# A pre-norm transformer layer on eight cores: sums of the second norm added up on VectorE in f32, and a wait of the second product split by column

## The chip, the cores and the metric

One Trainium2 chip, all 8 cores. Each core computes one of the 8 sequences of the batch (2048 positions by 2048 features) with all weights; the cores exchange nothing. The metric is the device time of the slowest core, in microseconds (us).

## The reference

```python
x = x + attention(layernorm(x), wq, bq, wk, bk, wv, bv, wo, bo)
x = x + ffn(layernorm(x), proj1, proj1_bias, proj2, proj2_bias)

def layernorm(x, eps=1e-5):
    m = mean(x); v = var(x)
    return (x - m) / sqrt(v + eps)

def ffn(x):
    h = gelu(x @ proj1.T + proj1_bias)      # 2048 -> 8192
    return h @ proj2.T + proj2_bias         # 8192 -> 2048
```

Attention has 16 query heads and 4 key heads of 128 features. The change lies in the sums that the second layernorm needs, and in the start of the product with proj2.

## The kernel before

Everything is held feature-major: a tile has 128 features on its partitions and positions along its free dimension. So a layernorm's mean and mean square are sums over partitions and over 16 chunks of 128 features, and TensorE makes them with a matrix of ones. The second part of the kernel works on half of the positions at a time (TH = 1024), first half 0, then half 1. Its stages are these.

**Wo stage** (32 tiles, n = 0 to 31, 16 for each half). For tile n TensorE multiplies one 128 x 2048 tile of wo with the attention output in 32 matmuls of 512 columns (L1102) into psD, which has two buffers (n % 2). VectorE then adds bias and residual (`residual`, L1160) into row n and casts the row to bf16 (L1167, into xb0 for half 0 and xb1 for half 1). ScalarE squares the row into sq2 (L1127), two buffers. Rows of half 0 stay in r1acc; rows of half 1 live in r1b, three buffers: SP loads the row's input into r1b (L1149), VectorE adds, ScalarE's queue stores the row to r1T (L1130), and SP may load the row three later when that store has landed. TensorE may begin tile n when the residual of tile n - 2 is done.

**The sums** (`sums`, L1076 and L1079). After tile n TensorE adds one chunk, that of row n - 2 (in half 1 n - 3), to the running sums: four matmuls of 512 columns with the bf16 ones, two for the row into psS2 and two for the square into psSS2, accumulated in PSUM over 16 chunks. The last three chunks follow the first three tiles of the next stage. ScalarE squares row n when the sums of row n - 2 are out of the way (r_sums), since sq2 has two buffers.

**The norm.** When the 16 chunks of a half are summed, ScalarE and VectorE make the scale and the shift in turn (`norm2_scale`, `norm2_var`, `norm2_shift`; five instructions through one f32 buffer t22), and VectorE applies them to the 16 chunks with a multiply and an add each (`norm2`, L1038 and L1040). For half 0 this lies in VectorE's order between the residuals of half 1, two chunks to a tile; for half 1 inside the first block of the feed-forward.

**The feed-forward** runs 8 blocks, b = 0 to 7, four for each half. A block has 16 tiles of the first product (32 matmuls each, L1206, into psD), each followed by a Gelu on ScalarE (L1244) that writes one 128 x 1024 column of hblk, and then 16 tiles of the second product (32 matmuls each, L1226, into psS2 or psSS2), each followed by an addition on VectorE (L1269, or L1260 in a half's last block). Ahead of a block's second product TensorE waits for all 16 Gelus: `t.wait_ge(h_gelu, (b + 1) * HB)`.

**The weights** come through a ring of NR = 6 buffers w_bf of 128 x 2048 bf16, filled by transfers from POOL's queue (L291) in the order of use; a transfer starts when the tile that used the buffer before has been multiplied. POOL's queue also had two waits (xb_cast, x_sq) ahead of the fifth ring tile, as buffers 4 and 5 shared their place with a staging buffer of the first norm.

The names `psS`, `psSS` in the trace stand for psS2 and psSS2 here, `sq` for sq2, `xb` for xb0 and xb1, `t` for t22.

Of the kernel before, what the change touches and what calls it, by code (L numbers as in the profile page):

```python
# [37 lines left out]
RING = 6  # L38
LAG = 3

NR = 6

NX = 4
KB = 1024
# [2 lines left out]
def build_nc():  # L47
# [29 lines left out]
    def sem(name):  # L77
        return es.enter_context(nc.semaphore(name))
# [3 lines left out]
    def at(name, rows, cols, dt, off):  # L82
        return nc.alloc_sbuf_tensor_at(name, [rows, cols], dt, offset=base + off)


    ident = at("ident_s", 128, 128, BF16, 0)
    ones128 = at("ones128", 128, 128, BF16, 256)
    b1f = at("b1f", 128, NHC, F32, 1792)
    cos_s = at("cos_s", 128, H, F32, 2048)
    ssin_s = at("ssin_s", 128, H, F32, 2112)  # L90
# [32 lines left out]
    def q_at(h, t0):  # L123
# [36 lines left out]
          for i in range(2)]  # L160
# [6 lines left out]
           for i in range(3)]  # L167
    sq2 = [at(f"sq2{i}", 128, TH, BF16, LO + 36 * KB + 2 * KB * i)
           for i in range(2)]
    t22 = at("t22", 128, TH, F32, LO + 36 * KB)  # L170
    ab2 = at("ab2", 128, TH, BF16, LO + 40 * KB)
    bma2 = at("bma2", 128, TH, BF16, LO + 42 * KB)
    xb0 = at("xb0", 128, NC_ * TH, BF16, LO + 44 * KB)
# [1 line left out]
    with es, nc.Block() as block:  # L175
# [91 lines left out]

        @block.gpsimd
        def _(g):
            g.memset(ones128[:], 1.0).then_inc(consts_pool)  # L270

            g.memset(v1r[:, :, :, 128:129], 1.0).then_inc(v_ones)

            g.wait_ge(xb_cast, 2)
            for w in range(NW):
                if w == W_V + 4:
                    g.wait_ge(consts_in, 16 * 11)
                    g.tensor_copy(ident[:], identf[:]).then_inc(consts_pool)
                if w == W_Q + 4:

                    g.wait_ge(xb_cast, 16)
                    g.wait_ge(x_sq, 16)
                if w >= W_Q + NR:
                    ring_free(g, w - W_Q - NR)
                if w < KVH:
                    done = wk_in[w]
                elif W_V <= w < W_V + 4:
                    done = wv_in[w - W_V]
                else:
                    done = w_in[ring(w) % NR]  # L290
                g.dma_start(out=tile(w), in_=tile_rows(w)).then_inc(done, 16)  # L291
# [723 lines left out]
        rb_cast = sem("rb_cast")  # L1015
        r_sq = sem("r_sq")
        r_sums = sem("r_sums")
        r1_st = [sem(f"r1_st{i}") for i in range(3)]
        ln2_dve = sem("ln2_dve")
        ln2_act = sem("ln2_act")  # L1020
# [4 lines left out]
        o_st = [sem(f"o_st{i}") for i in range(3)]  # L1025
        r1_in = sem("r1_in")
        NWO = 2 * NC_

        def norm2_rows(hf):
            return xb0 if hf == 0 else xb1  # L1030
# [10 lines left out]

        def norm2_var(v, hf):
            v.wait_ge(ln2_act, 3 * hf + 1)
            v.scalar_tensor_tensor(out=t22[:], in0=psSS2[:], scalar=1.0 / C,
                                   in1=t22[:], op0=ALU.mult, op1=ALU.subtract
                                   ).then_inc(ln2_dve)

        def norm2_shift(v, hf):
# [3 lines left out]
                                   ).then_inc(ln2_dve)  # L1052

        def norm2_scale(a, hf):
            a.wait_ge(r_sums, (hf + 1) * NC_)
            if hf == 1:

                a.wait_ge(xn2_done, NC_)
            a.activation(t22[:], psS2[:], AF.Square,
                         scale=f32(1.0 / C)).then_inc(ln2_act)  # L1060
            a.wait_ge(ln2_dve, 2 * hf + 1)
            a.activation(t22[:], t22[:], AF.Ln, bias=f32(EPS)).then_inc(ln2_act)
            a.wait_ge(ln2_act, 3 * hf + 2)
            a.activation(ab2[:], t22[:], AF.Exp,
                         scale=f32(-0.5)).then_inc(ln2_act)

        def sums(t, m):
            hf, i = divmod(m, NC_)
            t.wait_ge(rb_cast, m + 1)
            t.wait_ge(r_sq, m + 1)  # L1070
            if m == NC_:
                t.wait_ge(ln2_dve, 2)
            rows = norm2_rows(hf)
            for ns in range(2):
                sl = slice(ns * 512, (ns + 1) * 512)
                t.matmul(psS2[:, sl], ones128[:],  # L1076
                         rows[:, i * TH + ns * 512:i * TH + (ns + 1) * 512],
                         start=(i == 0), stop=(i == NC_ - 1))
                last = t.matmul(psSS2[:, sl], ones128[:], sq2[m % 2][:, sl],  # L1079
                                start=(i == 0), stop=(i == NC_ - 1))  # L1080
            last.then_inc(r_sums)

        psX.close()
# [6 lines left out]
        @block.tensor  # L1090
        def _(t):
            t.wait_ge(att_out, NU)
            for n in range(NWO):
                hf, i = divmod(n, NC_)
                w = W_O + n
                tile_in(t, w)
                if n >= 2:
                    t.wait_ge(r1_sum, n - 1)
                for c in range(NC_):
                    for ns in range(2):  # L1100
                        o = q_at(c, hf * TH + ns * 512)
                        last = t.matmul(  # L1102
                            psD[n % 2][:, ns * 512:(ns + 1) * 512],
                            tile(w)[:, c * 128:(c + 1) * 128],
                            attfm[:, o:o + 512],
                            start=(c == 0), stop=(c == NC_ - 1))
                last.then_inc(wo_mm)
                if 2 <= n < NC_ + 2:
                    sums(t, n - 2)
                if n >= NC_ + 3:  # L1110
                    sums(t, n - 3)

        def r1_rows(n):
            hf, i = divmod(n, NC_)
# [2 lines left out]
        @block.scalar  # L1117
        def _(a):
            for n in range(NWO):
                hf, i = divmod(n, NC_)  # L1120
                if n >= 2:
                    a.wait_ge(r_sums, n - 1)
                if n == NC_:
                    norm2_scale(a, 0)
                    a.wait_ge(ln2_act, 3)
                a.wait_ge(r1_sum, n + 1)
                a.activation(sq2[n % 2][:], r1_rows(n),  # L1127
                             AF.Square).then_inc(r_sq)
                if hf == 1:
                    a.dma_start(out=r1T[i * 128:(i + 1) * 128, :],  # L1130
                                in_=r1b[i % 3][:]).then_inc(r1_st[i % 3], 16)

        @block.sync
        def _(sync):

            sync.wait_ge(q_mm, NU - PRE)
            for i in range(NC_):
                sync.dma_start(out=r1acc[:, i * TH:(i + 1) * TH],
                            in_=xT[i * 128:(i + 1) * 128, 0:TH]
                            ).then_inc(x0_in[i], 16)  # L1140


            sync.wait_ge(onT_mm, NU)
            for k in range(NC_):
                if k >= 3:
                    sync.wait_ge(r1_st[k % 3], 16 * (k // 3))
                    sync.wait_ge(r_sq, NC_ + k - 2)
                    sync.wait_ge(rb_cast, NC_ + k - 2)
                sync.dma_start(out=r1b[k % 3][:],  # L1149
                            in_=xT[k * 128:(k + 1) * 128, TH:T]  # L1150
                            ).then_inc(x1_in[k % 3], 16)

        def residual(v, n):
            hf, i = divmod(n, NC_)
# [15 lines left out]
        @block.vector  # L1170
        def _(v):
            for n in range(NWO + 2):
                if n >= 2:
                    residual(v, n - 2)
                if n == NC_ + 3:
                    norm2_var(v, 0)
                    norm2_shift(v, 0)
                if NC_ + 4 <= n < NC_ + 12:
                    norm2(v, 0, 2 * (n - NC_ - 4))
                    norm2(v, 0, 2 * (n - NC_ - 4) + 1)  # L1180


        psh = psD
# [7 lines left out]
        def _(t):  # L1191
            for hf in range(2):
                t.wait_ge(xn2_done, (hf + 1) * NC_)
                for hb in range(NHB):
                    b = hf * NHB + hb
                    for hc in range(HB):
                        n = b * HB + hc
                        w = W_F + 32 * b + hc
                        tile_in(t, w)
                        if n >= 2:  # L1200
                            t.wait_ge(h_gelu, n - 1)
                        else:
                            t.wait_ge(r1_sum, NWO - 1 + n)
                        for c in range(NC_):
                            for ns in range(2):
                                last = t.matmul(  # L1206
                                    psh[n % 2][:, ns * 512:(ns + 1) * 512],
                                    tile(w)[:, c * 128:(c + 1) * 128],
                                    xn2_cols(hf, c, ns),
                                    start=(c == 0), stop=(c == NC_ - 1))  # L1210
                        last.then_inc(h_mm)
                        if n < 3:
                            sums(t, NWO - 3 + n)
                    t.wait_ge(h_gelu, (b + 1) * HB)
                    if b == 0:
                        t.wait_ge(ln2_dve, 4)
                    for i in range(NC_):
# [167 lines left out]
```

## Time and profile before

| what | us |
|---|---|
| median of 3 runs | 3025.89 (3023.58 to 3048.29) |
| the profiled execution | 3024.89 |
| its span, slowest core | 3023.3 |
| other cores' spans | 3017.0 to 3023.2 |
| TensorE busy | 2897.0 |
| VectorE busy | 767.5 |
| ScalarE busy | 831.7 |

The profile is of one execution, on its slowest core; the span runs from the first to the last instruction, and the execution takes 1.6 us more than its span. The stages by the chain of waits: first norm, keys and values to about 270 us, attention to 986, the Wo stage to 1234, the feed-forward to 3018. A matmul's listed duration holds its way through the array, so that listed durations overlap; what a matmul costs in a run of them is the distance from one start to the next.

### The profile page before, as it was taken

The numbers are of one execution on the slowest core, as the hardware profiler recorded it, in microseconds if no ns is written. First come the engines' busy times: TensorE is split into PE (matmuls) and PEld (weight loads), VectorE is DVE, ScalarE is ACT, GpSimd is POOL, SyncE is SP. The second block draws the span as 40 slices with busy tenths as digits, with TensorE's granted clock in tenths as the row PEclk, the third lists the DMA queues.
The fourth block names the chain that finished last, engine by engine and source line by source line (L and its number), as shares of the span: only waits on it lengthen the run. The fifth ranks groups of instructions, "written<-read, shape, count | busy, mean of one in ns | idle before, by whom it ended". The sixth has DMA issues, their size and how long they took to land.

```text
span 3023.3 us, 41281 instructions; the slowest of 8 cores (3017.0 to 3023.3 us)
## 1 busy us (share of the span) xinstructions
PE 2897.0 (96%) x16464; PEld 1433.0 (47%) x16464; DVE 767.5 (25%) x1298; ACT 831.7 (28%) x772; POOL 167.4 (6%) x319
## 2 busy tenths in 40 slices
PE   2799999999999999999999999999999999999999
PEld 0245666666666444444444444444444444444444
DVE  2343656555554225301001001001001001001001
ACT  1436777777778111210110110110110110100100
POOL 1000000000000000000000000000000000000000
PEclk7899999999999999999999999999999999999999
DMA  8300000000004448644444444459644444444454
GB/s 200 109 17 15 14 10 16 8 16 16 8 16 120 78 80 194 136 76 76 76 73 77 77 77 77 77 94 227 125 77 77 77 74 76 76 75 77 77 99 124
DMA packets 62824, 233.83 MB, mean 77 GB/s; under 512 B 7984, under 2 KB 8240, under 8 KB 60592
## 3 DMA queue, kind: packets, MB, share of 16 engines
q0 software_dynamic: 44928, 163.60, 32.6%
q1 hardware_dynamic: 13824, 58.73, 5.9%
q10 hardware_dynamic: 3888, 8.86, 0.8%
q8 instruction: 139, 2.28, 0.3%
q14 instruction: 45, 0.37, 0.0%
HBM read 369.57 MB, written 25.17 MB: 131 GB/s over the span
## 4 chain that ended last, share of the span: by engine, by line
PE 92%; DVE 3%; ACT 2%; DMA 2%; issue 2%; ACTq 0%; DVEq 0%
PE psD L1206 29%; PE psS L1226 15%; PE psSS L1226 15%; PE psD L1102 7%; PE pv L849 7%; PE sc L810 7%; PE psQ L827 6%; PE psk L471 2%; PE psvt L485 2%; DMA b2f<-b_fm 2%; ACT pr L915 1%; DVE pr L929 1%; PE psN L370 1%; PE psT L866 1%; PE psSS L1079 0%
## 5 line engine op out<-in xcount | busy, mean ns | idle before, releaser
L1206 PE MATMUL psD<-xb,w_bf 128*128 128x512 bf16 x4096 | 885.8, 379 | 0.0
L1206 PEld LDWEIGHTS psD<-xb,w_bf 128*128 128x128 bf16 x4096 | 400.8, 98 | 483.3
L1244 ACT ACTIVATE hblk<-psD,b1f 128x1024 bf16<-128x1024 f32 x128 | 142.6, 1114 | 1512.7 <-PE psD L1206 1512.7
L1226 PE MATMUL psS<-hblk,w_bf 128*128 128x512 bf16 x2048 | 452.4, 379 | 12.6 <-ACT hblk L1244 12.6
L1226 PE MATMUL psSS<-hblk,w_bf 128*128 128x512 bf16 x2048 | 452.5, 379 | 0.0
L849 PE MATMUL pv<-v,pr 128*128 128x129 bf16 x4096 | 320.4, 220 | 11.7 <-DVE on L963 9.7
L849 PEld LDWEIGHTS pv<-v,pr 128*128 128x128 bf16 x4096 | 271.3, 97 | 125.3 <-issue 24.5
L1226 PEld LDWEIGHTS psS<-hblk,w_bf 128*128 128x128 bf16 x2048 | 199.8, 98 | 256.1 <-issue 16.3
L1226 PEld LDWEIGHTS psSS<-hblk,w_bf 128*128 128x128 bf16 x2048 | 200.4, 98 | 241.6
L915 ACT ACTIVATE pr<-sc,up_b 128x1024 bf16<-128x1024 f32 x256 | 282.2, 1114 | 107.3 <-PE sc L810 107.0
L810 PE MATMUL sc<-qbuf,kbuf 128*128 128x512 bf16 x1024 | 303.9, 378 | 3.6 <-ACT pr L915 2.2
L915 ACT ACTIVATE pr<-sc,low_b 128x1024 bf16<-128x1024 f32 x256 | 278.9, 1113 | 54.9 <-PE sc L810 54.8
L1269 DVE TENSOR_TENSOR r1acc<-psS,r1acc 128x1024 f32<-128x1024 f32 x48 | 58.8, 1224 | 896.4 <-PE psS L1226 896.4
L827 PE MATMUL psQ<-xn,w_bf 128*128 128x512 bf16 x928 | 257.0, 379 | 9.0 <-DVE qbuf L949 9.0
L1102 PE MATMUL psD<-qbuf,w_bf 128*128 128x512 bf16 x1024 | 227.4, 381 | 0.8 <-DVE qbuf L974 0.8
L291 POOL DMA_DIRECT2D w_bf<-p_t x256 | 135.1, 528 | 1655.5 <-PE psD L1206 809.8
L1102 PEld LDWEIGHTS psD<-qbuf,w_bf 128*128 128x128 bf16 x1024 | 100.5, 98 | 122.8 <-issue 3.2
L827 PEld LDWEIGHTS psQ<-xn,w_bf 128*128 128x128 bf16 x928 | 87.9, 98 | 107.2 <-issue 11.0
L1269 DVE TENSOR_TENSOR r1acc<-psSS,r1acc 128x1024 f32<-128x1024 f32 x48 | 58.8, 1225 | 273.0 <-PE psSS L1226 273.0
L929 DVE SCALAR_TENSOR_TENSOR pr<-pr,emask_s 128x512 bf16<-128x512 bf16 x128 | 87.0, 689 | 120.4 <-ACT pr L915 119.9
L471 PE MATMUL psk<-xn,wkbf 128*128 128x512 bf16 x256 | 60.6, 392 | 41.9 <-DVE xn L656 41.9
L1260 DVE SCALAR_TENSOR_TENSOR r1b<-psS,b2f,r1acc 128x1024 f32<-128x1024 f32 x16 | 20.5, 1283 | 314.6 <-PE psS L1226 314.6
(92 smaller groups left out, 1176.0 us busy)
## 6 DMA issues: line engine op xcount, KB each, us to landing
w_bf<-p_t POOLq DMA_DIRECT2D x256, 512.0 KB, 5.5
xst<-x_t SPq DMA_DIRECT2D x16, 1024.0 KB, 7.3
w_bf<-wo_t POOLq DMA_DIRECT2D x32, 512.0 KB, 5.7
outT<-r1b SPq DMA_DIRECT2D x32, 512.0 KB, 9.2
w_bf<-wq_t POOLq DMA_DIRECT2D x16, 512.0 KB, 6.2
r1acc<-xT SPq DMA_DIRECT2D x16, 512.0 KB, 16.4
r1b<-xT SPq DMA_DIRECT2D x16, 512.0 KB, 7.8
r1T<-r1b ACTq DMA_DIRECT2D x16, 512.0 KB, 8.9
```

Of the source, the lines that this page charges most:

```text
L291: g.dma_start(out=tile(w), in_=tile_rows(w)).then_inc(done, 16)
L471: last = t.matmul(psk[n % 2][:], tile(o)[:, c * 128:(c + 1) * 128], xn1[:, x0:x0 + 512], start=(c == 0), stop=(c == NC_ - 1))
L810: last = t.matmul(sc[g % 2][:, jj * 512:(jj + 1) * 512], kbuf[:, o:o + 128], qbuf[:, q:q + 512], start=True, stop=True)
L827: last = t.matmul(psQ[:], tile(q_tile(h))[:, c * 128: (c + 1) * 128], xn1[:, o:o + 512], start=(c == 0), stop=(c == NC_ - 1))
L849: last = t.matmul(pv[half][:, k * 129:(k + 1) * 129], pr[g % RING][:, o:o + 128], v1r[:, 2 * p + jj, kv, :], start=(p == 0 and jj == 0 and ...
L915: a.activation(pr[g % RING][:], sc[g % 2][:], AF.Exp, bias=bias[h % 2][:, qb:qb + 1], scale=f32(SCALE)).then_inc(sc_exp)
L929: v.scalar_tensor_tensor(out=part, in0=part, scalar=1.0 if first_mixed(g) else float(np.e), in1=factors, op0=ALU.mult, op1=ALU.mult).then_ ...
L1102: last = t.matmul(psD[n % 2][:, ns * 512:(ns + 1) * 512], tile(w)[:, c * 128:(c + 1) * 128], attfm[:, o:o + 512], start=(c == 0), stop=(c ...
L1206: last = t.matmul(psh[n % 2][:, ns * 512:(ns + 1) * 512], tile(w)[:, c * 128:(c + 1) * 128], xn2_cols(hf, c, ns), start=(c == 0), stop=(c ...
L1226: last = t.matmul(pso2[n % 2][:, ns * 512:(ns + 1) * 512], tile(w)[:, hc * 128:(hc + 1) * 128], hblk[:, o:o + 512], start=(hc == 0), stop= ...
L1244: a.activation(hblk[:, hc * TH:(hc + 1) * TH], psh[n % 2][:], AF.Gelu, bias=b1f[:, k:k + 1]).then_inc(h_gelu)
L1269: v.tensor_add(r1acc[:, cs], pso2[n % 2][:], r1acc[:, cs]).then_inc(o_acc)
```

## The change

The sums over the 16 chunks leave TensorE. VectorE adds each row to acc_r (`add_row`) and each square to acc_q (`add_square`), both f32 of 128 x 1024, and TensorE multiplies only the two totals of a half with a matrix of f32 ones: four matmuls a half, after tile 17 for half 0, and after the second tile of the feed-forward for half 1. ScalarE's square of row n waits for the addition of square n - 2 in place of the sums; in half 1 it thus no longer waits for a later tile's matmuls. acc_r and acc_q take the place of two ring buffers, so NR goes from 6 to 4, and POOL's two waits for the staging buffer go. t22 becomes two buffers in places that are free by then. The second product's wait for all 16 Gelus becomes one wait for each Gelu, in the first of the block's 16 tiles.

```diff
-NR = 6
+NR = 4
...
+    ones_f = at("ones_f", 128, 128, F32, 1152)
...
-    t22 = at("t22", 128, TH, F32, LO + 36 * KB)
+    acc_r = at("acc_r", 128, TH, F32, LO + 16 * KB)
+    acc_q = at("acc_q", 128, TH, F32, LO + 20 * KB)
+    t22 = [at(f"t22{i}", 128, TH, F32, QB + (28 + 32 * i) * KB)
+           for i in range(2)]
...
+            g.memset(ones_f[:], 1.0)
             g.memset(ones128[:], 1.0).then_inc(consts_pool)
...
-                if w == W_Q + 4:
-
-                    g.wait_ge(xb_cast, 16)
-                    g.wait_ge(x_sq, 16)
...
         def norm2_scale(a, hf):
-            a.wait_ge(r_sums, (hf + 1) * NC_)
+            a.wait_ge(r_sums, hf + 1)
...
-        def sums(t, m):
-            hf, i = divmod(m, NC_)
-            t.wait_ge(rb_cast, m + 1)
-            t.wait_ge(r_sq, m + 1)
-            if m == NC_:
+        def sums(t, hf):
+            t.wait_ge(acc_r_add, (hf + 1) * (NC_ - 1))
+            t.wait_ge(acc_q_add, (hf + 1) * (NC_ - 1))
+            if hf == 1:
                 t.wait_ge(ln2_dve, 2)
-            rows = norm2_rows(hf)
             for ns in range(2):
                 sl = slice(ns * 512, (ns + 1) * 512)
-                t.matmul(psS2[:, sl], ones128[:],
-                         rows[:, i * TH + ns * 512:i * TH + (ns + 1) * 512],
-                         start=(i == 0), stop=(i == NC_ - 1))
-                last = t.matmul(psSS2[:, sl], ones128[:], sq2[m % 2][:, sl],
-                                start=(i == 0), stop=(i == NC_ - 1))
+                t.matmul(psS2[:, sl], ones_f[:], acc_r[:, sl],
+                         start=True, stop=True)
+                last = t.matmul(psSS2[:, sl], ones_f[:], acc_q[:, sl],
+                                start=True, stop=True)
             last.then_inc(r_sums)
...
                 last.then_inc(wo_mm)
-                if 2 <= n < NC_ + 2:
-                    sums(t, n - 2)
-                if n >= NC_ + 3:
-                    sums(t, n - 3)
+                if n == NC_ + 1:
+                    sums(t, 0)
...
                 if n >= 2:
-                    a.wait_ge(r_sums, n - 1)
-                if n == NC_:
-                    norm2_scale(a, 0)
-                    a.wait_ge(ln2_act, 3)
+                    a.wait_ge(acc_q_add, added(n - 2))
                 a.wait_ge(r1_sum, n + 1)
                 a.activation(sq2[n % 2][:], r1_rows(n),
                              AF.Square).then_inc(r_sq)
                 if hf == 1:
                     a.dma_start(out=r1T[i * 128:(i + 1) * 128, :],
                                 in_=r1b[i % 3][:]).then_inc(r1_st[i % 3], 16)
+                if n == NC_ + 1:
+                    norm2_scale(a, 0)
...
                     sync.wait_ge(rb_cast, NC_ + k - 2)
+                    sync.wait_ge(acc_r_add, added(NC_ + k - 3))
...
+        def add_row(v, m):
+            hf, i = divmod(m, NC_)
+            if i == 0:
+                return
+            if i == 1 and hf == 1:
+                v.wait_ge(r_sums, 1)
+            v.wait_ge(r1_sum, m + 1)
+            if i >= 2:
+                v.wait_ge(acc_r_add, added(m - 1))
+            v.tensor_add(acc_r[:], r1_rows(m - 1) if i == 1 else acc_r[:],
+                         r1_rows(m)).then_inc(acc_r_add)
+
+        def add_square(v, m):
+            hf, i = divmod(m, NC_)
+            if i == 0:
+                return
+            v.wait_ge(r_sq, m + 1)
+            if i >= 2:
+                v.wait_ge(acc_q_add, added(m - 1))
+            v.tensor_add(acc_q[:], sq2[(m - 1) % 2][:] if i == 1 else acc_q[:],
+                         sq2[m % 2][:]).then_inc(acc_q_add)
...
                 if n >= 2:
                     residual(v, n - 2)
+                    add_row(v, n - 2)
+                if n >= 3:
+                    add_square(v, n - 3)
...
-                        if n < 3:
-                            sums(t, NWO - 3 + n)
-                    t.wait_ge(h_gelu, (b + 1) * HB)
+                        if n == 1:
+                            sums(t, 1)
...
                         for hc in range(HB):
+                            if i == 0:
+                                t.wait_ge(h_gelu, b * HB + hc + 1)
```

(`added(m)` counts the additions that are done once row m has been added: 15 to a half.)

**TensorE in the Wo stage.** Before, each tile of 32 matmuls is followed by four of the sums; here tiles 16 and 17 of the 32 (ones_44 is the bf16 matrix, w_bf_82 and so on are ring buffers):

```order
L1102 MATMUL psD<-qbuf,w_bf_82 128x512 [waits w_in4,r1_sum]
L1102 MATMUL psD<-qbuf,w_bf_82 128x512 x31
L1076 MATMUL psS<-xb_124,ones_44 128x512 [waits rb_cast,r_sq]
L1079 MATMUL psSS<-sq_119,ones_44 128x512
L1076 MATMUL psS<-xb_124,ones_44 128x512
L1079 MATMUL psSS<-sq_119,ones_44 128x512
```

After the change the two tiles ahead of the sums and the one behind them stand so:

```order
L1111 MATMUL psD<-qbuf,w_bf_79 128x512 x31
L1111 MATMUL psD<-qbuf,w_bf_80 128x512 [waits w_in1,r1_sum]
L1111 MATMUL psD<-qbuf,w_bf_80 128x512 x31
L1086 MATMUL psS<-acc_r,ones_f 128x512 [waits acc_r_add,acc_q_add]
L1088 MATMUL psSS<-acc_q,ones_f 128x512
L1086 MATMUL psS<-acc_r,ones_f 128x512
L1088 MATMUL psSS<-acc_q,ones_f 128x512
L1111 MATMUL psD<-qbuf,w_bf_81 128x512 [waits w_in2,r1_sum]
```

The four matmuls behind every tile are gone; four with f32 operands stand behind tile 17 alone, and four more in the feed-forward.

**VectorE in the Wo stage, half 1.** Before, one tile of the eight in which half 0 is normalized (r1b_116 is the row, xb_76 its bf16 copy, xb_124 the rows of half 0):

```order
L1160 SCALAR_TENSOR_TENSOR r1b_116<-psD,bof,r1b_116 128x1024 [waits wo_mm,x1_in0]
L1167 CAST xb_76<-r1b_116 128x1024 [waits r1_sum]
L1038 TENSOR_TENSOR xb_124<-xb_124,ab_122 128x1024
L1040 TENSOR_TENSOR xb_124<-xb_124,bma_123 128x1024 [waits xn2_half]
L1038 TENSOR_TENSOR xb_124<-xb_124,ab_122 128x1024
L1040 TENSOR_TENSOR xb_124<-xb_124,bma_123 128x1024 [waits xn2_half]
```

After the change the same tile has eight instructions:

```order
L1190 SCALAR_TENSOR_TENSOR r1b_115<-psD,bof,r1b_115 128x1024 [waits wo_mm,x1_in0]
L1197 CAST xb_77<-r1b_115 128x1024 [waits r1_sum]
L1170 TENSOR_TENSOR acc_r<-acc_r,r1b_115 128x1024 [waits r1_sum,acc_r_add]
L1180 TENSOR_TENSOR acc_q<-acc_q,sq_118 128x1024 [waits r_sq,acc_q_add]
L1049 TENSOR_TENSOR xb_126<-xb_126,ab_124 128x1024
L1051 TENSOR_TENSOR xb_126<-xb_126,bma_125 128x1024 [waits xn2_half]
L1049 TENSOR_TENSOR xb_126<-xb_126,ab_124 128x1024
L1051 TENSOR_TENSOR xb_126<-xb_126,bma_125 128x1024 [waits xn2_half]
```

The two additions stand between the cast and the norm's four instructions.

**TensorE at the start of a second product.** Before, the first matmul of the first tile carries the wait for the Gelus:

```order
L1206 MATMUL psD<-xb_124,w_bf_81 128x512 x31
L1226 MATMUL psS<-hblk,w_bf_82 128x512 [waits h_gelu,ln2_dve,w_in4]
L1226 MATMUL psS<-hblk,w_bf_82 128x512 x31
L1226 MATMUL psSS<-hblk,w_bf_83 128x512 [waits w_in5]
L1226 MATMUL psSS<-hblk,w_bf_83 128x512 x31
```

After the change every second matmul of that tile carries one:

```order
L1262 MATMUL psS<-hblk,w_bf_79 128x512 [waits ln2_dve,w_in0,h_gelu]
L1262 MATMUL psS<-hblk,w_bf_79 128x512
L1262 MATMUL psS<-hblk,w_bf_79 128x512 [waits h_gelu]
L1262 MATMUL psS<-hblk,w_bf_79 128x512
L1262 MATMUL psS<-hblk,w_bf_79 128x512 [waits h_gelu]
L1262 MATMUL psS<-hblk,w_bf_79 128x512
```

The first matmul now asks for the block's first Gelu, and only the 31st for the last.

## Rows read from the trace of the kernel before

**Rows 1.** The page: busy time, share of the span and instructions of each engine.
```profile
PE 2897.0 (96%) x16464; PEld 1433.0 (47%) x16464; DVE 767.5 (25%) x1298; ACT 831.7 (28%) x772; POOL 167.4 (6%) x319
```
**Rows 2.** The page: the chain that ended last, by engine.
```profile
PE 92%; DVE 3%; ACT 2%; DMA 2%; issue 2%; ACTq 0%; DVEq 0%
```
**Rows 3.** The chain, 1100 to 1150 us: start, length, what (Wo stage).
```profile
1109.46 0.22 PE psS L1076
1109.68 0.22 PE psSS L1079
...
1110.33 6.91 PE psD L1102 x32
...
1118.10 6.91 PE psD L1102 x32
```
**Rows 4.** Groups of instructions, 980 to 1350 us: busy, mean ns | idle before.
```profile
L1076 PE MATMUL psS<-xb,ones 128*128 128x512 bf16 x64 | 24.3, 379 | 0.0
L1079 PE MATMUL psSS<-sq,ones 128*128 128x512 bf16 x64 | 24.3, 379 | 0.0
```
**Rows 5.** The chain, 1565 to 1600 us, from first to second product.
```profile
1569.72 1.12 ACT hblk L1244
1570.85 0.35 issue
1571.20 7.07 PE psS L1226 x32
1578.26 6.91 PE psSS L1226 x32
```
**Rows 6.** Who waited for whom, whole span: us in total, times, longest.
```profile
PE psS L1226 <- ACT hblk L1244: 12.6, 8, 1.6
```
**Rows 7.** The chain, 960 to 1060 us, two steps of attention.
```profile
964.02 0.46 PE pv L849 x8
964.49 0.43 PE sc L810 x2
```
**Rows 8.** The page: an f32 addition of 128 x 1024 on VectorE.
```profile
L1269 DVE TENSOR_TENSOR r1acc<-psS,r1acc 128x1024 f32<-128x1024 f32 x48 | 58.8, 1224 | 896.4 <-PE psS L1226 896.4
```
**Rows 9.** VectorE in order of time, Wo stage, half 1: start, length, instruction, idle before.
```profile
1143.66 1.28 DVE L1160 SCALAR_TENSOR_TENSOR r1b<-psD,bof,r1b 128x1024 f32<-128x1024 f32 x1 [5.82 <-DMA r1b<-xT]
1145.04 0.69 DVE L1167 CAST xb<-r1b 128x1024 bf16<-128x1024 f32 x1
1145.65 0.69 DVE L1038 TENSOR_TENSOR xb<-xb,ab 128x1024 bf16<-128x1024 bf16 x1
...
1148.45 1.28 DVE L1160 SCALAR_TENSOR_TENSOR r1b<-psD,bof,r1b 128x1024 f32<-128x1024 f32 x1
```
**Rows 10.** ScalarE in order of time, same place.
```profile
1148.46 1.06 ACT L1127 ACTIVATE sq<-r1b 128x1024 bf16<-128x1024 f32 x1 [6.71 <-PE psSS L1079]
1148.48 0.33 ACTq L1130 DMA_DIRECT2D r1T<-r1b  x1
```
**Rows 11.** Transfers, 1110 to 1234 us: KB each, median us from issue to landing.
```profile
r1T<-r1b ACTq DMA_DIRECT2D x15, 512.0 KB, 8.9
r1b<-xT SPq DMA_DIRECT2D x13, 512.0 KB, 8.0
```
**Rows 12.** Transfers, 2016 to 2127 us, columns as in rows 11.
```profile
w_bf<-p_t POOLq DMA_DIRECT2D x16, 512.0 KB, 10.1
outT<-r1b SPq DMA_DIRECT2D x15, 512.0 KB, 10.0
r1acc<-r1T SPq DMA_DIRECT2D x15, 512.0 KB, 10.7
```
**Rows 13.** Stretches: length; busy us of PE, PEld, DVE, ACT, POOL; clock, DMA share, GB/s.
```profile
1109.60:1233.80 124.20, 124.20 (x577) 56.29 (x576) 54.59 (x66) 18.88 (x18) 8.78 (x17) 1.00 0.76 181
...
2016.00:2127.00 111.00, 110.31 (x512) 50.05 (x513) 19.25 (x15) 0.33 (x1) 8.11 (x16) 1.00 0.95 207
```
**Rows 14.** The weight tiles' transfers, 1900 to 2150 us.
```profile
DMA to landing us min/median/max: 5.4/5.8/10.7
```

More of the change, by code:

```diff
@@ L1017, in build_nc @@
         r_sums = sem("r_sums")
+        acc_r_add = sem("acc_r_add")
+        acc_q_add = sem("acc_q_add")
         r1_st = [sem(f"r1_st{i}") for i in range(3)]
@@ L1027, in build_nc, with added @@
         NWO = 2 * NC_
+        def added(m):
+            hf, i = divmod(m, NC_)
+            return hf * (NC_ - 1) + max(i, 1)
         def norm2_rows(hf):
@@ L1043, in norm2_var @@
             v.wait_ge(ln2_act, 3 * hf + 1)
-            v.scalar_tensor_tensor(out=t22[:], in0=psSS2[:], scalar=1.0 / C,
-                                   in1=t22[:], op0=ALU.mult, op1=ALU.subtract
+            v.scalar_tensor_tensor(out=t22[hf][:], in0=psSS2[:], scalar=1.0 / C,
+                                   in1=t22[hf][:], op0=ALU.mult, op1=ALU.subtract
                                    ).then_inc(ln2_dve)
@@ L1054, in norm2_scale @@
         def norm2_scale(a, hf):
-            a.wait_ge(r_sums, (hf + 1) * NC_)
+            a.wait_ge(r_sums, hf + 1)
             if hf == 1:
                 a.wait_ge(xn2_done, NC_)
-            a.activation(t22[:], psS2[:], AF.Square,
+            a.activation(t22[hf][:], psS2[:], AF.Square,
                          scale=f32(1.0 / C)).then_inc(ln2_act)
             a.wait_ge(ln2_dve, 2 * hf + 1)
-            a.activation(t22[:], t22[:], AF.Ln, bias=f32(EPS)).then_inc(ln2_act)
+            a.activation(t22[hf][:], t22[hf][:], AF.Ln, bias=f32(EPS)).then_inc(ln2_act)
             a.wait_ge(ln2_act, 3 * hf + 2)
-            a.activation(ab2[:], t22[:], AF.Exp,
+            a.activation(ab2[:], t22[hf][:], AF.Exp,
                          scale=f32(-0.5)).then_inc(ln2_act)
-        def sums(t, m):
-            hf, i = divmod(m, NC_)
-            t.wait_ge(rb_cast, m + 1)
-            t.wait_ge(r_sq, m + 1)
-            if m == NC_:
+        def sums(t, hf):
+            t.wait_ge(acc_r_add, (hf + 1) * (NC_ - 1))
+            t.wait_ge(acc_q_add, (hf + 1) * (NC_ - 1))
+            if hf == 1:
                 t.wait_ge(ln2_dve, 2)
-            rows = norm2_rows(hf)
             for ns in range(2):
                 sl = slice(ns * 512, (ns + 1) * 512)
-                t.matmul(psS2[:, sl], ones128[:],
-                         rows[:, i * TH + ns * 512:i * TH + (ns + 1) * 512],
-                         start=(i == 0), stop=(i == NC_ - 1))
-                last = t.matmul(psSS2[:, sl], ones128[:], sq2[m % 2][:, sl],
-                                start=(i == 0), stop=(i == NC_ - 1))
+                t.matmul(psS2[:, sl], ones_f[:], acc_r[:, sl],
+                         start=True, stop=True)
+                last = t.matmul(psSS2[:, sl], ones_f[:], acc_q[:, sl],
+                                start=True, stop=True)
             last.then_inc(r_sums)
@@ L1151, in _ @@
                             ).then_inc(x1_in[k % 3], 16)
+        def add_row(v, m):
[10 more added lines that the diff above has]
+        def add_square(v, m):
+            hf, i = divmod(m, NC_)
+            if i == 0:
[5 more added lines that the diff above has]
+                         sq2[m % 2][:]).then_inc(acc_q_add)
         def residual(v, n):
@@ L1180, in _ @@
                     norm2(v, 0, 2 * (n - NC_ - 4) + 1)
+            add_square(v, NWO - 1)
         psh = psD
```

## The prediction

> **What bounds the kernel now.** I read four views, from the whole to the place. The page's busy times say that TensorE works 96% of the span [rows 1], and the page's chain gives it 92% [rows 2]: what leaves TensorE's row of work, or a gap in it, is worth its full length as long as nothing else becomes late. The chain in order of time shows how a Wo tile is spent: 6.91 us of matmuls, then the sums at 0.22 each, and a tile starts every 7.77 us (1110.33 to 1118.10) [rows 3]. There is no gap: the sums had 0.0 idle ahead of them [rows 4], so they are pure TensorE work on the path. The same chain at a second product shows the other place: TensorE is done, a Gelu of 1.12 follows, then 0.35 in which nothing visible is waited for, and the first tile then takes 7.07 in place of 6.91 [rows 5]. The list of waits counts this: 12.6 us in 8 waits, the longest 1.6 [rows 6]. So the path is TensorE's order of work in both stages, and the question is what VectorE, the r1b buffers and the smaller weight ring do to it.
>
> **The change part by part.**
>
> *Sums removed.* The groups count 64 + 64 matmuls, four for each of 32 chunks [rows 4]. One chunk costs 7.77 - 6.91 = 0.86 us [rows 3], so 32 chunks give back 27.5 us. A matmul's listed 379 ns is not its price in a run; the distance between starts, 0.216, is.
>
> *Sums added.* Eight matmuls of 512 columns with f32 operands. The trace has no f32 matmul. From below, each costs what a bf16 one does: 8 x 0.216 = 1.7 us. From above, each costs sixteen times that, and the eight eat all of the 27.5; a cost below nothing is excluded, since TensorE must run them on the path. Between ends a factor of 16 apart I take the middle by ratio, four times the bf16 row: 0.86 each, 6.9 us together. The Trainium skill, "FP8 and Floating Point Precision", TensorE Precision Notes, says that a true f32 product is made in four passes through the array; by that price too the sum would be 6.9, and no run here shows it yet.
>
> *The second product's wait.* A block gives back its wait, 12.6 / 8 = 1.58 [rows 6], and the slower first tile, 7.07 - 6.91 = 0.16 [rows 5]: 1.74, for 8 blocks 13.9 us. The last Gelu is then due at the 31st matmul, 30 x 0.216 = 6.5 us after the tile's start, and comes 1.2 us after it, so its cover is 5 us. What the 15 further waits per block cost when they find their Gelu done is bounded by two rows. In attention, pairs of score matmuls, each pair with a wait of its own, run at 0.43 for two, which is the plain 2 x 0.216 [rows 7]: nothing. At worst each wait empties the engine as the one before did, 0.35 + 0.16 = 0.51 [rows 5], for 128 waits 65.3 us. I take nothing, since the attention row shows just such waits and the Gelus are long done.
>
> *VectorE's additions.* Sixty of f32, 128 x 1024. The nearest row is an f32 addition of that size with one operand in PSUM, 1.22 us [rows 8]; from below the bf16 norm instruction beside it, 0.69 [rows 9]. I take 1.22. A tile now costs VectorE, from start to start: residual 1.38, cast 0.61 [rows 9], two additions 2.44, and in eight tiles of half 1 the norm's four instructions, 2.80 (1145.65 to 1148.45) [rows 9]. That is 4.4 us in most tiles and 7.2 in those eight, against a TensorE tile of 6.91. So VectorE falls behind by 0.3 in each of the eight, 2.6 at the end. A residual may start 6.91 - 1.28 = 5.6 us after its tile's end before TensorE stands still, as psD has two buffers. Cost nothing; without that cover it would be 2.6 us.
>
> *The norm of half 0* hangs in VectorE's order ahead of the residual of tile 18, which is behind it. It starts when the sums are done, four f32 matmuls or 3.5 us after tile 17, and is five instructions of at most 1.28 us, 6.4: 9.9 us, while tile 18 ends 3.5 + 6.9 = 10.4 us after tile 17. It fits; what it would miss goes to the same 5.6 us. The waits of the totals on the additions are covered too: the last addition of half 0 ends some 3.2 us after tile 16 (1.38 + 0.61 + 1.22), and TensorE asks for it after tile 17, 6.9 later; in half 1 two tiles lie between.
>
> *The r1b buffers.* In half 1 a row's buffer goes round every three tiles: residual, store, load, residual. Before, the square and the store stood behind the sums of a later tile: a store issued at 1148.48 for the residual of 1143.66, 4.8 us later [rows 9, 10], and VectorE waited for the load. Now the square follows the residual, so that the store starts 1.4 us after it. With landings of 8.9 and 8.0 [rows 11] the round is 18.3 us, against 3 x 6.91 = 20.7 that TensorE gives. The transfers get denser: a share of 0.76 over a tile of 7.77 becomes 0.76 x 7.77 / 6.91 = 0.85 [rows 13]. Where the share is 0.95, landings are 10.0 and 10.7 [rows 12, 13]; the round would be 22.1, 1.4 too long, and 13 dependent tiles would fall 6.1 behind, of which 5.6 are covered. Cost nothing to 0.5; I take nothing.
>
> *The ring of four.* A weight tile's transfer is issued when its buffer is read out and is due three tiles later, 20.7 us. POOL's issue takes 0.5 (8.78 us for 17) [rows 13] and the longest landing, in the densest stretch, was 10.7 [rows 14]. Some 9.5 us remain; that cover hides the edit. POOL's two waits that go, and the buffer's own wait that comes earlier in its order, have only later weight tiles behind them, which attention needs much later; the extra memset stands where all engines wait for x. Nothing.
>
> *The sum*, on the profiled execution of 3024.9: 27.5 - 6.9 + 13.9 = 34.5 us, so 2990.4. That execution lies 1.0 below the median of the runs shown, well inside what separates one run from the next. About 1% is what a measurement of this kernel can tell from no change, so "faster" begins at 3025.9 x 0.99 = 2995.6: the forecast clears it by 5.2 us, which the f32 matmuls would use up at 12.1 us, 1.5 each.
>
> **The rivals.**
>
> *The f32 totals cost what they save.* For it: no row prices them, and they stand alone on the path. Against it: only eight are left of 128. At the upper bound the first part is worth nothing: 3024.9 - 13.9 = 3011.0, within 1%.
>
> *Half 1 of the Wo stage keeps its pace.* VectorE already waited for r1b there [rows 9], the transfers get denser, and VectorE's tile is longer than TensorE's. If the round through store and load holds the tile at 7.77, 13 tiles lose 0.86 each, 11.2 us: 2990.4 + 11.2 = 3001.6, within 1%. Against it: the store starts 3.4 us earlier after its residual than before.
>
> *The weight ring starves TensorE.* This one ends slower. With four buffers the period of a tile cannot be below (6.91 + 0.5 + landing) / 4; it decides from a landing of 20.2 us on, and with twice the longest seen, 21.4, a tile takes 7.20, 0.29 more, over 288 tiles of Wo and feed-forward 83.5 us: 3073.9. For it: in half 1 three kinds of transfer share the engines, and the ring loses a third of its depth in every tile. Against it: the median landing is 5.8 and the longest 10.7 [rows 14].
>
> *Each column's wait empties TensorE*, the upper bound above: 2990.4 + 65.3 = 3055.7, slower by just 1.0%. Against it stand the pairs in attention [rows 7].
>
> **How the numbers follow.** The forecast gets 0.70; with the f32 matmuls between 1.7 and 12 us its own range is 2985 to 2996, and 0.04 of it I count as within 1%. The f32 totals eating their gain get 0.10, half 1 at its old pace 0.11, the starved ring 0.04, the emptying waits 0.05, of which 0.02 may still be read as within 1%. Faster: 0.66. Same: 0.04 + 0.10 + 0.11 + 0.02 = 0.27. Slower: 0.04 + 0.03 = 0.07. The range goes down to 2983, a little below the cheapest f32 price (2985.2), and up to 3011, where the f32 totals eat all; it leaves out the two slow rivals and some of the edges.
>
> **What would show it.** In the chain, Wo tiles one behind the other at 6.91 with no sums between, one group of four f32 matmuls at about 0.86 each after tile 17 and one after the second tile of the feed-forward. At the eight second products, the first tile at 6.91 with no Gelu in the chain. VectorE's additions at 1.1 to 1.2 us; its residuals in half 1 starting up to some 3 us after their tile. The granted clock at 1.00 in these stretches as now [rows 13]. I am wrong if TensorE waits for a residual or a weight tile in half 1, if the f32 group takes over 6 us, if the first tile of a second product takes clearly longer than 6.91, or if the time is above 2996.

## The result, and the profile after

| | before | after |
|---|---|---|
| median of 15 runs, us | 3046.91 | 3012.65 |
| lowest | 3023.58 | 2987.36 |
| ratio after to before, 95% interval | | 0.9893 (0.9861 to 0.9925) |
| the profiled execution | 3024.89 | 3012.85 |

The change makes the kernel about 1.1% faster, as forecast, but the median of 3012.65 us lies 1.65 above the range that was given, and 22.3 above the forecast of 2990.4. In some executions of either kernel two or more cores have a mean granted clock of about 0.978 in place of 0.987 to 0.990, which raises the time by about 24 us, so that the runs of before fall mainly at 3024 to 3026 and 3046 to 3049, and those of after at 2987 to 2990 and 3011 to 3016; six runs far above these levels are not in the ratio. By their times six of the 15 runs of each kernel are in the lower group; the medians of these, 3024.2 and 2988.7, differ by 35.5 us where 34.5 was forecast.

The page's busy times and its chain by engine, against [rows 1, 2]:

```profile
PE 2901.6 (96%) x16352; PEld 1431.4 (48%) x16352; DVE 835.1 (28%) x1358; ACT 832.2 (28%) x772; POOL 167.6 (6%) x320
PE 93%; DVE 3%; DMA 2%; issue 1%; ACT 1%; ACTq 0%; DVEq 0%
```

VectorE has 68 us more, its 60 additions; TensorE has 112 matmuls fewer in the list (128 went, and the eight new ones are listed as two each) and is busy as long as before, because the page is that of a core with the lower clock. Four cores had it in this execution. Here are four of its eight cores, each with its span and its mean granted TensorE clock:

```profile
core 1: 2986.6 us, clock 0.988
core 2: 3010.8 us, clock 0.978
...
core 5: 3011.3 us, clock 0.978
...
core 7: 2978.5 us, clock 0.989
```

The table by stretches (columns as in [rows 13]) shows where, first for core 1, then for core 5:

```profile
160.00:270.00 110.00, 104.59 (x506) 47.66 (x504) 42.29 (x59) 44.58 (x54) 0.53 (x1) 1.00 0.03 6
300.00:400.00 100.00, 96.85 (x881) 61.22 (x878) 59.74 (x130) 76.11 (x70) 1.05 (x2) 1.00 0.07 12
```
```profile
160.00:270.00 110.00, 109.15 (x416) 45.02 (x415) 40.45 (x56) 33.46 (x42) 0.53 (x1) 0.81 0.04 6
...
290.00:300.00 10.00, 10.00 (x80) 6.24 (x79) 5.09 (x10) 7.34 (x7) 0.00 (x0) 0.81 0.01 2
300.00:400.00 100.00, 97.03 (x881) 61.40 (x879) 58.89 (x129) 75.68 (x70) 1.58 (x3) 1.00 0.09 13
```

From 160 to 270 us core 5 multiplies keys and values at 0.81 and does 416 matmuls in 110 us where core 1 does 506; it stays below 1.00 until 300, and from 300 to 400 both read 1.00. The Wo stage of core 1 begins at 985.9 and that of core 5 at 1008.8, as its chain of waits says:

```profile
1008.79 126.17 PE psD L1111 x576
```

So 22.9 of the 24.7 us between the two spans are there before the first Wo tile, and 1.7 more come in the first 18 Wo tiles, at whose start core 5's clock reads 0.64 (1008 to 1012 us). Of the changed code only the ring, the memset and POOL's two waits stand ahead of this; the sums and the split wait come later. So core 1, at 1.00 from 160 us on, is the one to read them from. Its chain from the Wo stage on (start, length, what), which answers to [rows 3]:

```profile
985.93 124.48 PE psD L1111 x576
1110.41 0.86 PE psS L1086 x2
1111.27 0.86 PE psSS L1088 x2
1112.13 0.86 PE psS L1086 x2
1112.98 0.86 PE psSS L1088 x2
1113.84 96.69 PE psD L1111 x448
1210.54 13.81 PE psD L1241 x64
1224.35 0.86 PE psS L1086 x2
...
1227.78 32.38 PE psD L1241 x150
```

Eighteen Wo tiles stand without a gap, 124.48 / 18 = 6.92 each, then four f32 matmuls at 0.86, then 14 tiles more. Each f32 matmul is listed as two (x2). Nothing else is on the path in this stretch. At the first of the second products, where [rows 5] showed a Gelu and a pause:

```profile
1319.94 4.53 PE psD L1241 x21
1324.48 6.91 PE psS L1262 x32
1331.38 6.91 PE psSS L1262 x32
```

The Gelu is gone from the chain, and the first tile takes 6.91. The groups of instructions on core 1 from 980 to 1350 us (columns as in [rows 4]):

```profile
L1180 DVE TENSOR_TENSOR acc_q<-acc_q,sq 128x1024 f32<-128x1024 f32 x28 | 34.1, 1217 | 0.1
L1190 DVE SCALAR_TENSOR_TENSOR r1b<-psD,bof,r1b 128x1024 f32<-128x1024 f32 x16 | 20.5, 1281 | 20.6 <-DMA r1b<-xT 11.9 <-PE psD L1111 8.5
L1086 PE MATMUL psS<-acc_r,ones_f 128*128 128x512 f32 x8 | 4.1, 592 | 0.0
```

An addition takes 1.22 us, and VectorE waited 11.9 us for r1b. Its list of waits before, of which [rows 9] show one, had 53.4:

```profile
DVE r1b L1160 <- DMA r1b<-xT: 53.4, 12, 6.9
```

VectorE in order of time, one of the eight full tiles, the residual of tile 27 and the latest one, of tile 30, which uses the same buffer:

```profile
1128.00 1.28 DVE L1190 SCALAR_TENSOR_TENSOR r1b<-psD,bof,r1b 128x1024 f32<-128x1024 f32 x1
1129.38 0.69 DVE L1197 CAST xb<-r1b 128x1024 bf16<-128x1024 f32 x1
1129.99 1.22 DVE L1170 TENSOR_TENSOR acc_r<-acc_r,r1b 128x1024 f32<-128x1024 f32 x1
1131.12 1.22 DVE L1180 TENSOR_TENSOR acc_q<-acc_q,sq 128x1024 f32<-128x1024 f32 x1
1132.26 0.68 DVE L1049 TENSOR_TENSOR xb<-xb,ab 128x1024 bf16<-128x1024 bf16 x1
...
1135.05 1.28 DVE L1190 SCALAR_TENSOR_TENSOR r1b<-psD,bof,r1b 128x1024 f32<-128x1024 f32 x1
...
1183.09 1.28 DVE L1190 SCALAR_TENSOR_TENSOR r1b<-psD,bof,r1b 128x1024 f32<-128x1024 f32 x1 [1.36 <-PE psD L1111]
...
1208.04 1.28 DVE L1190 SCALAR_TENSOR_TENSOR r1b<-psD,bof,r1b 128x1024 f32<-128x1024 f32 x1 [5.74 <-DMA r1b<-xT]
```

A tile is 7.05 us on VectorE (1128.00 to 1135.05), since an addition costs only 1.13 to 1.14 from start to start. The residual at 1208.04 belongs to tile 30, whose matmuls ended at 1113.84 + 13 x 6.906 = 1203.6 (a tile is 96.69 / 14 = 6.906): 4.4 us late, of 5.6 that are covered. ScalarE's store now follows the residual of 1128.00 after 1.4 us, as worked out:

```profile
1129.37 1.06 ACT L1131 ACTIVATE sq<-r1b 128x1024 bf16<-128x1024 f32 x1 [2.88 <-DVE r1b L1190]
1129.38 0.33 ACTq L1134 DMA_DIRECT2D r1T<-r1b  x1
```

On core 2, whose tiles came at another time, the cover ended just so, as its list of waits says:

```profile
PE psD L1241 <- DVE r1b L1190: 0.2, 1, 0.2
```

### The profile page after: what moved, and what is told of

The parts are those of the page before. It is cut to its first block, busy times and chain, and to the rows that moved or that the text cites. A ratio compares the mean times of both kernels' runs of the same rounds, so it can differ in the third digit from the quotient of the medians.

```text
span 3011.3 us, 41307 instructions; the slowest of 8 cores (2978.5 to 3011.3 us)
## 1 busy us (share of the span) xinstructions
PE 2901.6 (96%) x16352; PEld 1431.4 (48%) x16352; DVE 835.1 (28%) x1358; ACT 832.2 (28%) x772; POOL 167.6 (6%) x320
## 4 chain that ended last, share of the span: by engine, by line
PE 93%; DVE 3%; DMA 2%; issue 1%; ACT 1%; ACTq 0%; DVEq 0%
PE psD L1241 29%; PE psSS L1262 15%; PE psS L1262 15%; PE psD L1111 7%; PE pv L853 7%; PE sc L814 7%; PE psQ L831 6%; PE psk L475 2%; PE psvt L489 2%; DMA b2f<-b_fm 2%; ACT pr L919 1%; PE psN L374 1%; DVE pr L933 1%; PE psT L870 1%; PE psS L459 0%
## 5 line engine op out<-in xcount | busy, mean ns | idle before, releaser
L919 ACT ACTIVATE pr<-sc,low_b 128x1024 bf16<-128x1024 f32 x256 | 279.0, 1113 | 53.4 <-PE sc L814 53.4
L1296 DVE SCALAR_TENSOR_TENSOR r1b<-psS,b2f,r1acc 128x1024 f32<-128x1024 f32 x16 | 20.5, 1284 | 311.1 <-PE psS L1262 311.1
L475 PE MATMUL psk<-xn,wkbf 128*128 128x512 bf16 x256 | 66.7, 421 | 41.6 <-DVE xn L660 41.6
## 6 DMA issues: line engine op xcount, KB each, us to landing
r1acc<-xT SPq DMA_DIRECT2D x16, 512.0 KB, 18.3
```

Of the source, the lines that this page charges most:

```text
L475: last = t.matmul(psk[n % 2][:], tile(o)[:, c * 128:(c + 1) * 128], xn1[:, x0:x0 + 512], start=(c == 0), stop=(c == NC_ - 1))
L919: a.activation(pr[g % RING][:], sc[g % 2][:], AF.Exp, bias=bias[h % 2][:, qb:qb + 1], scale=f32(SCALE)).then_inc(sc_exp)
```

## The experiments

The kernels of one group below ran on the same chip and share the runs of the kernel before. Where a few us matter I give, beside the ratio, a second number that leaves out the cores with the lower clock: the median of all listed core spans with a mean clock of 0.985 or more, of the kernel and of the kernel before beside it.

**The first four: controls and the two halves of the change.**

The kernel before, as it was.

> The kernel before, unchanged, run under a name of its own, so that the clock of each of its cores is listed. Theory A (the terms of the prediction hold, and the changed kernel's time lies above the range because some of its cores ran their first products at a granted clock of 0.81, which has nothing to do with the change): ratio 1.000 to the kernel before, and here too some executions have cores at a mean clock of 0.978 with a span some 24 us longer, while the others have 0.988 and 3017 to 3024 us. Rival B (the change itself, by its smaller ring or its extra memset, brings the lower clock on): all cores of this kernel at 0.988 to 0.989 in every execution.

Measured: ratio 0.9999 (0.999 to 1.0009), and no core of it at 0.978, so what theory A expected of the clock did not come about here. Two executions of the group come near the second level: the profiled one of the next kernel, which has the ring of six, with four cores at 0.977 to 0.980 (3034.94 us), and one of the kernel before with two cores at 0.981 and 0.982 (3035.34 us). That speaks against rival B, but two executions do not settle it.

The column waits alone:

```diff
-                    t.wait_ge(h_gelu, (b + 1) * HB)
...
                         for hc in range(HB):
+                            if i == 0:
+                                t.wait_ge(h_gelu, b * HB + hc + 1)
```

> The kernel before with the second product's wait split by column, and nothing else. Theory A: 8 x 1.74 = 13.9 us less, ratio 0.9954; the first tile of each second product at 6.91 us. Rival C (the part alone gives back less, and only both parts together free TensorE, or each wait costs some of what it saves): under 10 us, ratio above 0.9967.

Measured: ratio 0.9959 (0.994 to 0.9978); core spans 3006.65 against 3020.6 (76 and 198 spans), 14.0 us less. The chain of one core at the first second product:

```profile
1334.85 10.14 PE psD L1206 x47
1344.99 6.91 PE psS L1227 x32
1351.90 6.91 PE psSS L1227 x32
```

The tile is at 6.91 here too, with the old sums still in place. Theory A's 13.9 holds, and rival C falls for this part.

The profiled execution (3034.94 us) also shows that a mean clock of 0.978 need not come from the first products. Cores 2 and 3 read 0.81 there, but cores 0 and 1 read 0.81 at the end of the feed-forward, from about 2885 us to the end, while cores 2 and 3 read 1.00. Core 1, a tile of the last second product and the table by stretches:

```profile
2893.95 8.40 PE psS L1227 x32
```
```profile
2900.00:3000.00 100.00, 100.00 (x382) 41.44 (x381) 15.41 (x12) 0.00 (x0) 5.28 (x10) 0.81 0.57 116
```

A tile takes 8.40 there in place of 6.91.

The changed kernel with the old wait:

```diff
+                    t.wait_ge(h_gelu, (b + 1) * HB)
...
-                            if i == 0:
-                                t.wait_ge(h_gelu, b * HB + hc + 1)
```

> The changed kernel with the one wait for all 16 Gelus put back: the sums on VectorE and the ring of four alone. Theory A: 27.5 - 6.9 = 20.6 us less than the kernel before, ratio 0.9932; the Gelu's wait of 12.6 us is back. Rival C: under 16 us, ratio above 0.9947.

Measured: ratio 0.9928 (0.9915 to 0.9942); core spans 3000.1 against 3020.6 (44 spans), 20.5 us less. The wait is back with its number of before [rows 6]:

```profile
PE psS L1261 <- ACT hblk L1279: 12.6, 8, 1.6
```

The two parts add up: 14.0 + 20.5 = 34.5.

The ring of four alone:

```diff
-NR = 6
+NR = 4
...
-                if w == W_Q + 4:
-
-                    g.wait_ge(xb_cast, 16)
-                    g.wait_ge(x_sq, 16)
```

> The kernel before with a ring of four weight buffers in place of six, and without POOL's two waits for the staging buffer. Theory A: nothing, ratio 1.000 within the interval; TensorE waits for no weight tile. Rival B (the ring is what brings on the lower clock, or starves TensorE in half 1): more executions with cores at 0.978 than the unchanged kernel has, or over 10 us more, ratio above 1.003.

Measured: ratio 1.0002 (0.9992 to 1.0012), core spans 3020.15 against 3020.6. TensorE's list of waits has no weight tile in it, and no core stood at 0.978. Nor has the list of any core in the changed kernel's profile, where a Wo tile comes every 6.91 us in place of 7.77. The smaller ring costs nothing that shows.

**The second four, on another chip: the clock, the price of a wait, VectorE's room, the f32 matmuls.**

The changed kernel once more.

> The changed kernel, unchanged, beside the kernel before once more, with the clock of each core listed. Theory A (the terms hold, 34.5 us less; what lay above the range came from cores at a mean clock of 0.978, which neither the kernel before nor the ring of four showed in the last four kernels' runs): ratio 0.9886, 2990 to 2992 us, with no cores at 0.978 here. Rival B (it is the changed kernel as a whole that brings on the lower clock): cores at 0.978 in about half of its executions again, and times of 3011 to 3016 us.

Measured: ratio 0.9893 (0.9832 to 0.9954), median 3013.41 against 3048.62 of the kernel before. Core spans 2984.0 against 3019.15 (30 and 124 spans), 35.2 us less. On this chip cores at 0.977 to 0.980 came up again, and in the kernel before as well: of its 16 executions in which no core was below 0.97, nine had two or four such cores and took 3045.9 to 3051.6 us, and seven had none and took 3021.2 to 3024.7. Of the changed kernel's four such executions three had two such cores (3004.8 to 3013.4 us). So theory A expected wrongly that there would be none, and rival B falls all the same: the kernel before does it too, and by the same 24 us. Whether one of the two kernels does it more often, counts as small as these do not tell.

A wait in each tile of the second product:

```diff
-                            if i == 0:
-                                t.wait_ge(h_gelu, b * HB + hc + 1)
+                            t.wait_ge(h_gelu, b * HB + hc + 1)
```

> The changed kernel with a wait for each Gelu in all 16 tiles of a second product in place of the first one alone: 8 x 15 x 16 = 1920 more waits, each long fulfilled. Theory A (a fulfilled wait costs TensorE nothing): the same time as the changed kernel within 2 us, tiles at 6.91 us. Rival D (each has a small price, hidden in the first tile's 16 but paid all the same): 10 ns each would be 19 us more, tiles at 7.07.

Measured: ratio 0.9886 (0.9846 to 0.9926); core spans 2984.0, those of the changed kernel to the digit. Two tiles of one core, the first with 16 waits in either kernel, the second with 16 here alone:

```profile
1323.34 6.91 PE psS L1261 x32
1330.25 6.91 PE psSS L1261 x32
```

A fulfilled wait costs TensorE nothing that 1920 of them would show. Rival D falls.

One more addition on VectorE in eight tiles (its result is used by nothing):

```diff
+            if hf == 1 and 2 <= i < 10:
+                v.wait_ge(acc_r_add, added(m))
+                v.tensor_add(t22[0][:], acc_r[:], acc_r[:]).then_inc(x_add)
```

> The changed kernel with one more f32 addition of 128 x 1024 on VectorE, of no use to the result, in each of the eight tiles in which half 0 is normalized. Theory A (VectorE's order is hidden up to the 5.6 us of cover and then comes onto the path): an addition takes 1.14 us from start to start, a tile 7.05 + 1.14 = 8.2 on VectorE against 6.91 on TensorE, 10.2 behind after eight tiles; TensorE stands still for some 4 to 6 us, waiting for r1b, ratio about 0.0016 above the changed kernel's. Rival E (VectorE was on the path already, or the r1b buffers take it up): 9 us more or more; Rival F (it has far more room): nothing.

Measured: ratio 0.9924 (0.9881 to 0.9966); core spans 2991.1, 7.1 above the changed kernel. On every core TensorE's list of waits has the same new line, and on two of them 0.3 and 0.8 us more stand at the first feed-forward tile:

```profile
PE psD L1112 <- DVE r1b L1198: 5.9, 5, 1.3
```

On core 1 a VectorE tile with the added instruction (L1177) stands so:

```profile
1127.71 1.28 DVE L1198 SCALAR_TENSOR_TENSOR r1b<-psD,bof,r1b 128x1024 f32<-128x1024 f32 x1
...
1129.70 1.22 DVE L1173 TENSOR_TENSOR acc_r<-acc_r,r1b 128x1024 f32<-128x1024 f32 x1
1131.02 1.23 DVE L1177 TENSOR_TENSOR t<-acc_r 128x1024 f32<-128x1024 f32 x1
...
1136.10 1.28 DVE L1198 SCALAR_TENSOR_TENSOR r1b<-psD,bof,r1b 128x1024 f32<-128x1024 f32 x1
```

With its own wait for the sum before it, which it follows after 1.32 us where other additions follow after 1.13, the added instruction made the tile 8.39 us, 1.48 over TensorE's; eight tiles are 11.8 behind, of which 5.6 are covered: 6.2. Theory A's form holds; the wait of 5.9 lies in its 4 to 6, and its 10.2 was low by that delay. The spans' 7.1 is above it, and some 1 us of that is not accounted for. So VectorE had room for what the change gave it, and for little more.

The totals written in bf16, and summed with the bf16 ones:

```diff
-                t.matmul(psS2[:, sl], ones_f[:], acc_r[:, sl],
+                t.matmul(psS2[:, sl], ones128[:], tot_r[hf][:, sl],
                          start=True, stop=True)
...
-            v.tensor_add(acc_r[:], r1_rows(m - 1) if i == 1 else acc_r[:],
+            v.tensor_add(tot_r[hf][:] if i == NC_ - 1 else acc_r[:],
+                         r1_rows(m - 1) if i == 1 else acc_r[:],
                          r1_rows(m)).then_inc(acc_r_add)
```

(and the same for the squares).

> The changed kernel in which the last addition of each half writes its total in bf16, so that TensorE sums the totals with the bf16 ones; the running totals stay f32. Theory A (the f32 matmuls cost 0.86 each on the path): 8 x 0.216 = 1.7 in place of 6.9 us, 5.1 us less than the changed kernel, ratio about 0.9869 to the kernel before. Rival G (the f32 matmuls' time is free, as something else is late there): the same as the changed kernel.

Measured: ratio 0.9883 (0.981 to 0.9957), too wide to say more; core spans 2978.15, 5.9 below the changed kernel (34 and 30 spans). The chain of one core at the sums of half 0:

```profile
1100.52 0.22 PE psS L1090
1100.73 0.21 PE psSS L1092
1100.95 0.22 PE psS L1090
1101.16 0.22 PE psSS L1092
```

0.86 us for the four in place of 3.43, so 5.1 for both halves. Rival G falls: the f32 matmuls' time was on the path. On two cores TensorE waited here for a residual of half 1, 1.3 us on one and this on the other:

```profile
PE psD L1115 <- DVE r1b L1196: 1.7, 2, 1.4
```

**The last two: the same pair again.** The edits are those above.

The changed kernel.

> The changed kernel a second time, beside the version with bf16 totals, because the last comparison left few executions to compare. Theory A: ratio 0.9886 to the kernel before (34.5 us less), 2988 to 2992 us where all cores have a mean clock of 0.987 or more.

Measured: median 2990.64 against 3024.9. In this group the kernel before had all cores at 0.987 or more in every execution that is compared, while one of the changed kernel's six had four cores at 0.975 to 0.981 (3015.17 us); that one is in the ratio of 0.9904 (0.9874 to 0.9933). The other five took 2988.8 to 2990.6. Core spans 2985.5 against 3019.25 (56 and 80 spans), 33.8 less. In the profiled execution core 0 has a wait for a residual of half 1 too:

```profile
PE psD L1241 <- DVE r1b L1190: 0.9, 1, 0.9
```

The bf16 totals.

> The version with bf16 totals a second time. Theory A: 5.1 to 6 us less than the changed kernel, ratio 0.9867 to 0.9870 to the kernel before; in the trace each group of four sums takes 0.86 us in place of 3.43. Rival H (the r1b buffers take part of it back, as one core of the last look waited 1.7 us for a residual): 3.5 to 5 us less than the changed kernel.

Measured: ratio 0.9886 (0.9846 to 0.9926), again with one such execution (3008.73); the three with all cores at 0.987 or more took 2981.6 to 2984.1. Core spans 2979.0 (36 spans), 6.5 below the changed kernel. Twice, then, some 6 us less, so by the spans this version is a little ahead of both kernels; the intervals of the ratios are too wide to show it, and rival H is not seen in the spans. The chain accounts for 5.1 of the 5.9 and 6.5; the rest is no more than what the changed kernel's own spans differ by from group to group (2984.0 and 2985.5).

## Why the prediction was right or wrong

**The direction and the parts were right.** *Sums removed*, 27.5 us: tiles stand at 6.91 with nothing between them. *Sums added*: the value in the middle by ratio, 0.86 each, is what the trace lists; the four passes of the Trainium skill, "FP8 and Floating Point Precision", TensorE Precision Notes, agree with that length. That the middle between two ends a factor of 16 apart came out to the digit is luck as far as the rows go, since none of them priced an f32 matmul. The version with bf16 totals shows that this time is on the path. Together 20.5 measured alone against 20.6. *The second product's wait*: 14.0 alone against 13.9, and the lower bound of nothing for a fulfilled wait was the right end; the rival of the emptying engine would have shown 0.51 for each of 1920 more. *The ring of four*: nothing, measured alone.

**VectorE and the r1b buffers were hidden, with less to spare than the working says.** The additions are dearer in length than in distance (1.22 and 1.14), so VectorE falls behind by 0.14 a tile and not 0.3. But the round of the r1b buffers was taken with two medians, 8.9 and 8.0, as 18.3 us, and from the residual at 1183.09 (tile 27) to that at 1208.04 (tile 30, the same buffer) core 1 took 25.0. So the latest residual came 4.4 us after its tile, where some 3 were expected at most, and on other cores TensorE stood still for 0.2 and 0.9. That TensorE waits for a residual was named as a sign of being wrong; it came, worth next to nothing. The rival that half 1 keeps its old pace did not come about. The 5.9 us of the extra addition are another matter: they come from VectorE's longer tile, not from the round through store and load.

**What failed is the base of the sum.** The step reads: "That execution lies 1.0 below the median of the runs shown, well inside what separates one run from the next." Of the three runs shown, one was 3048.29, which I took for scatter; it is a second level, 24 us above the first, that nine of the 15 runs of before reach or pass. So what separates one run from the next is not scatter about one level but a step of 24 us, and the range had no term for it. From the base of 3024.9 the changed kernel should take 2990.4 and takes 2987.4 to 2990.0; in the other executions 34.5 less than some 3047 is 3012.5, and the median of 3012.65 stands there. The range needed that second level at its upper end; it stopped at 3011 because its bounds were those of the change alone. Level against level the change is worth what was summed: 35.5 us here and 35.2 and 33.8 by the spans of the two later groups, for 34.5. Why the clock of a pair of cores falls was not tried and stays open. Shown is that the kernel before reaches the same level by the same 24 us (no profile of such an execution shows where in its span); that in the changed kernel's profile the 0.81 is over before the Wo stage begins; and that it is not bound to that place, since two cores of the column waits alone had it in the last block of the feed-forward.

## What to carry to other kernels

A sum over chunks that TensorE makes with ones can be kept as a running total on an engine with room, and only the totals need TensorE: here 128 matmuls became 8, and the price of f32 is paid on those 8 alone. A wait for a whole block can be split into waits for its parts at no price when the parts are long done, and it then costs only the part that is late. Before giving an engine more work, set its time for one tile against the bottleneck's tile: at 7.05 against 6.91 it was hidden by the second buffer for eight tiles, at 8.39 it was not.

## What was not expected of the hardware

The granted clock read 0.81 of full speed for 110 us and more, neither 1.00 (2.4 GHz) nor 0.50 (1.2 GHz). In the table by stretches of the profiled execution, from 150 to 270 us, cores 2 and 3 had 0.81 while cores 0 and 1 of the same die had 0.99 and 0.98, all of them busy with matmuls, and from 1450 us on, in the feed-forward, all had 1.00. Cores 0 and 1, 2 and 3, 4 and 5, 6 and 7 fell as pairs in the lists of clocks. The Trainium skill, "TensorE: Matmul & The Clock Gate", Part 1, tells of a third value of 13/16, or 81.2%, that takes a whole die at once. The value agrees with these rows; the extent does not, since here it took one pair of a die. The column waits alone show the same late in the span: from 2900 to 2980 us cores 0 and 1 read 0.81, cores 2 and 3 of that die 1.00, all four busy with matmuls.

An f32 matmul of 512 columns stands in the trace as two instructions of 592 ns each, and a pair takes 0.86 us from start to start.
